# Attention scores six units ahead, probabilities normalised in place, and W3's low part on VectorE

### What does this kernel compute?

```python
q = jnp.einsum('bpm,hmd->bphd', fp8_round(query_input), fp8_round(W_Q)) + b_Q
k = jnp.einsum('bpm,hmd->bphd', fp8_round(key_input), fp8_round(W_K)) + b_K
v = jnp.einsum('bpm,hmd->bphd', fp8_round(value_input), fp8_round(W_V)) + b_V
scores = jnp.einsum('bqhd,bkhd->bhqk', q, k) / attn_scale
scores = jnp.where(causal[None, None], scores, jnp.float32(IGNORE))
pattern = jax.nn.softmax(scores, axis=-1)
z = jnp.einsum('bkhd,bhqk->bqhd', v, pattern)
out = jnp.einsum('bqhd,hdm->bqm', z, W_O) + b_O
...
h = jax.nn.silu(g) * v
eo = jnp.einsum('etf,ehf->eth', h, W3) + b3[:, None, :]
```

### What was edited?

Scores run six units ahead of the transposes in place of four. The two sets of four buffers (exponentials, normalised) become one set of eight, and GpSimd normalises in place; row minimum, sum and reciprocal have eight columns. A buffer comes free when its transposes are done. The four score banks stay. GpSimd's other work in a round stands two units later in its list. The subtraction that gives W3's low part moves from GpSimd to VectorE, in front of the reading of the gate product, and ScalarE rounds the fifth expert between the two x2 copies.

```diff
+LOOK = 6
+BUFS = 8
-        prob, pnorm = view(0, 4, SEQ), view(0, 4, SEQ)
-        smin, ssum, sinv = view(0, 4), view(0, 4), view(0, 4)
+        prob = view(0, BUFS, SEQ)
+        smin, ssum, sinv = view(0, BUFS), view(0, BUFS), view(0, BUFS)
...
-                    last = nc.tensor.transpose(PS[:, 4 + e, j * P:(j + 1) * P], pnorm[:, u % 4, j * P:(j + 1) * P], ident)
+                    last = nc.tensor.transpose(PS[:, 4 + e, j * P:(j + 1) * P], prob[:, u % BUFS, j * P:(j + 1) * P], ident)
...
-                    if u + 4 < UNITS or r.ahead:
-                        scores(r, u + 4)
+                    if u + LOOK < UNITS or r.ahead:
+                        scores(r, u + LOOK)
...
-                wait_past(act, g_n, r.i, UNITS, u - 3)
+                wait_past(act, p_t, r.i, UNITS, u - BUFS + 1)
                 act.wait_ge(d_min, at(r.i, UNITS, u + 1))
-                A(prob[:, u % 4, 0:n], PS[:, u % 4, 0:n], ACT.Exp, bias=smin[:, u % 4:u % 4 + 1], scale=-1.0,
-                  accum_out=ssum[:, u % 4:u % 4 + 1]).then_inc(a_e, 1)
+                b = u % BUFS
+                A(prob[:, b, 0:n], PS[:, u % 4, 0:n], ACT.Exp, bias=smin[:, b:b + 1], scale=-1.0,
+                  accum_out=ssum[:, b:b + 1]).then_inc(a_e, 1)
...
             for _, job, k in epilogue().table:
                 read(epilogue(), job, k)
-            for e in range(NE // 2, NE):
+                if (job, k) == ("x2T", 0):
+                    round_w3(NE // 2)
+            for e in range(NE // 2 + 1, NE):
                 round_w3(e)
...
-                    if u + 2 < UNITS or r.ahead:
-                        row_inv(r, u + 2)
+                    if u + LOOK - 2 < UNITS or r.ahead:
+                        row_inv(r, u + LOOK - 2)
...
-                    if u + 4 < UNITS or r.ahead:
-                        row_min(r, u + 4)
+                    if u + LOOK < UNITS or r.ahead:
+                        row_min(r, u + LOOK)
...
+            def w3_rest(e):
+                part = slice(e * FC * DIM, (e + 1) * FC * DIM)
+                ve.wait_ge(r_w3h, e + 1)
+                V.tensor_tensor(w3L[:, part], w3_raw[:, part], w3H[:, part].bitcast(F32), ALU.subtract).then_inc(r_w3l, 1)
...
             for _, job, k in r.table:
+                if job == "gate":
+                    for e in range(NE):
+                        w3_rest(e)
                 read(r, job, k)
...
-                    G.tensor_scalar(pnorm[:, u % 4, 0:n], prob[:, u % 4, 0:n], sinv[:, u % 4:u % 4 + 1], 1.0,
-                                    ALU.mult, ALU.mult).then_inc(g_n, 1)
-                    if r.tail and u == 12:
+                    b = u % BUFS
+                    G.tensor_scalar(prob[:, b, 0:n], prob[:, b, 0:n], sinv[:, b:b + 1], 1.0, ALU.mult, ALU.mult).then_inc(g_n, 1)
+                    if r.tail and u == 14:
                         out_rstd(r)
...
-            for e in range(NE):
-                part = slice(e * FC * DIM, (e + 1) * FC * DIM)
-                po.wait_ge(r_w3h, e + 1)
-                G.tensor_tensor(w3L[:, part], w3_raw[:, part], w3H[:, part].bitcast(F32), ALU.subtract).then_inc(r_w3l, 1)
```

More of the change, by code:

```diff
@@ L235, in decoder_kernel @@
         V_s = view(0, 2, TT, P)
-        prob, pnorm = view(0, 4, SEQ), view(0, 4, SEQ)
-        smin, ssum, sinv = view(0, 4), view(0, 4), view(0, 4)
+        prob = view(0, BUFS, SEQ)
+        smin, ssum, sinv = view(0, BUFS), view(0, BUFS), view(0, BUFS)
         PT = [view(0, TT, SEQ) for _ in range(4)]
         wO_raw = PT[0].rearrange("p a b -> p (a b)").rearrange("p (a b) -> p a b", b=DIM)
-        stage_w = [prob.rearrange("p a b -> p (a b)"), pnorm.rearrange("p a b -> p (a b)")]
+        stage_w = [prob[:, n * BUFS // 2:(n + 1) * BUFS // 2].rearrange("p a b -> p (a b)") for n in range(2)]
         w1_sb, w2_sb = view(1, NE * DC * FF), view(1, NE * DC * FF)
@@ L621, in _ @@
                 product(prologue(), job, k)
-            for u in (0, 2):
+            for u in range(0, LOOK, 2):
                 scores(prologue(), UNITS + u)
@@ L768, in run @@
                           PS[:, 4, 0:(t + 1) * P].rearrange("p (a b) -> p a b", b=P), ACT.Copy).then_inc(a_t, 1)
-                    if u + 4 < UNITS or r.ahead:
-                        exps(r, u + 4)
+                    if u + LOOK < UNITS or r.ahead:
+                        exps(r, u + LOOK)
                     for job, k in r.slot(u - 2):
@@ L784, in _ @@
                     k_exp_relu(prologue(), k)
-            for u in range(4):
+            for u in range(LOOK):
                 exps(prologue(), UNITS + u)
@@ L947, in row_min @@
                 ve.wait_ge(p_s, at(r.i, UNITS, u + 1))
-                V.tensor_reduce(smin[:, u % 4:u % 4 + 1], PS[:, u % 4, 0:n], AX_X, ALU.min).then_inc(d_min, 1)
+                V.tensor_reduce(smin[:, u % BUFS:u % BUFS + 1], PS[:, u % 4, 0:n], AX_X, ALU.min).then_inc(d_min, 1)
             def row_inv(r, u):
                 ve.wait_ge(a_e, at(r.i, UNITS, u + 1))
-                V.reciprocal(sinv[:, u % 4:u % 4 + 1], ssum[:, u % 4:u % 4 + 1]).then_inc(d_inv, 1)
+                V.reciprocal(sinv[:, u % BUFS:u % BUFS + 1], ssum[:, u % BUFS:u % BUFS + 1]).then_inc(d_inv, 1)
             def z_rest(r, p):
@@ L1055, in _ @@
                     V.tensor_scalar(wQ, wQ, -1.0 / HD ** 0.5, None, ALU.mult).then_inc(s_wscaled, 1)
-            for u in range(4):
+            for u in range(LOOK):
                 row_min(r, UNITS + u)
-            for u in range(2):
+            for u in range(LOOK - 2):
                 row_inv(r, UNITS + u)
@@ L1317, in run @@
                     wait_alone(po, d_inv, at(r.i, UNITS, u + 1))
-                    G.tensor_scalar(pnorm[:, u % 4, 0:n], prob[:, u % 4, 0:n], sinv[:, u % 4:u % 4 + 1], 1.0,
-                                    ALU.mult, ALU.mult).then_inc(g_n, 1)
-                    if r.tail and u == 12:
+                    b = u % BUFS
+                    G.tensor_scalar(prob[:, b, 0:n], prob[:, b, 0:n], sinv[:, b:b + 1], 1.0, ALU.mult, ALU.mult).then_inc(g_n, 1)
+                    if r.tail and u == 14:
                         out_rstd(r)
[L1322 to L1328, removed]
+                    if u in range(26, 30):
+                        x1_plus_bias(r, u - 26)
+                    if r.ahead and u in range(36, 40):
+                        x_plus_bias(r, u - 36)
+                    if r.ahead and u in range(40, 44):
+                        context_add(r, u - 40)
+                    if r.ahead and u == 45:
                         lin_rstd(r)
-                    if r.ahead and u in (50, 51):
-                        context_subtract(r, 2 * u - 100)
-                        context_subtract(r, 2 * u - 99)
+                    if r.ahead and u in (52, 53):
+                        context_subtract(r, 2 * u - 104)
+                        context_subtract(r, 2 * u - 103)
             for n in range(TT):
```

### What does the profiler show before the change?

The page is one execution under the profiler, slowest core; times in us unless marked ns, Lnnn a source line. Parts: engine busy times, 40 slices in busy tenths (PEclk is TensorE's granted clock), DMA queues, the critical chain, the costliest instruction groups (busy, mean ns, idle before and its releaser), DMA issues.

```text
span 1612.0 us, 31156 instructions
## 1 busy us (share of the span) xinstructions
PE 1339.6 (83%) x8670; PEld 878.0 (54%) x8671; DVE 1067.5 (66%) x2702; ACT 672.7 (42%) x1803; POOL 630.7 (39%) x1028
## 2 busy tenths in 40 slices
PE   4589999899799799899889898832999999999920
PEld 2355665575576476576566565531566666665610
DVE  5767667567667667757756766568566666666647
ACT  1356555546545546636645656521111111111122
POOL 1134325324424424423523524344344444444445
PEclk9799999999999999999999999965999999999965
DMA  4200000000000000000000000533111111111156
GB/s 149 82 1 14 27 14 15 29 14 14 29 14 14 29 14 15 28 2 27 28 3 27 1 1 14 181 136 142 42 46 46 47 48 46 46 46 46 46 195 234
DMA packets 48990, 78.65 MB, mean 49 GB/s; under 512 B 6736, under 2 KB 29776, under 8 KB 48464
## 3 DMA queue, kind: packets, MB, share of 16 engines
q1 hardware_dynamic: 41936, 58.04, 10.7%
q0 software_dynamic: 6912, 18.88, 3.7%
HBM read 59.22 MB, written 17.69 MB: 48 GB/s over the span
## 4 chain that ended last, share of the span: by engine, by line
PE 67%; DVE 14%; issue 8%; ACT 3%; POOL 3%; DMA 3%; SPq 1%; DVEq 0%; POOLq 0%; ACTq 0%
PE PS L659 15%; PE PS L592 9%; PE PS L682 7%; PE PS L570 6%; PE PS L580 6%; PE PS L510 6%; PE PS L453 3%; PE PS L501 2%; PE PS L673 2%; PE PS L573 2%; PE PS L446 2%; PE PS L474 2%; DMA arena<-x_rows 2%; DVE w3H L956 2%; PE PS L488 2%
## 5 line engine op out<-in xcount | busy, mean ns | idle before, releaser
L1318 POOL TENSOR_SCALAR arena<-arena 128x512 f32<-128x512 f32 (+3 forms) x512 | 274.7, 541 | 495.7 <-DVE arena L952 491.8
L748 ACT ACTIVATE arena<-PS,arena 128x512 f32<-128x512 f32 (+3 forms) x512 | 269.4, 529 | 151.6 <-DVE arena L948 143.4
L948 DVE TENSOR_REDUCE arena<-PS 128x1 f32<-128x512 f32 (+3 forms) x512 | 243.2, 478 | 51.0 <-PE PS L573 50.9
L659 PE MATMUL PS<-arena 128*128 x572 | 270.8, 596 | 0.7 <-DVE arena L1186 0.7
L580 PE MATMUL PS<-cst,arena 128*128 128x128 f32 x1280 | 216.5, 283 | 39.1 <-POOL arena L1318 31.4
L570 PE MATMUL PS<-w3L 64*128 64x512 f32 (+3 forms) x1536 | 190.8, 354 | 18.1 <-issue 16.9
L767 ACT ACTIVATE arena<-PS 128x512 f32<-128x512 f32 (+3 forms) x256 | 112.3, 439 | 183.8 <-PE PS L580 182.2
L580 PEld LDWEIGHTS PS<-cst,arena 128*128 128x128 f32 x1280 | 145.2, 145 | 71.0 <-POOL arena L1318 43.4
L826 ACT ACTIVATE hTH<-PS 128x512 fp32r<-128x512 f32 x71 | 42.4, 597 | 323.7 <-PE PS L673 323.7
L570 PEld LDWEIGHTS PS<-w3L 64*128 64x128 f32 x1536 | 116.4, 188 | 79.9 <-issue 59.0
L592 PE MATMUL PS<-arena 128*64 128x512 f32 (+3 forms) x1024 | 156.9, 448 | 1.8 <-DVE w3L L866 1.1
(11 more groups left out here) (158 smaller groups left out, 2277.8 us busy)
## 6 DMA issues: line engine op xcount, KB each, us to landing
arena<-expert_rows SPq DMA_DIRECT2D x16, 512.0 KB, 4.1
arena<-in_xT SPq DMA_DIRECT2D x8, 512.0 KB, 3.6
arena<-in_cT SPq DMA_DIRECT2D x8, 512.0 KB, 4.8
arena<-in_x SPq DMA_DIRECT2D x8, 512.0 KB, 3.5
x_rows<-arena SPq DMA_DIRECT2D x8, 512.0 KB, 3.2
arena<-in_W3T SPq DMA_DIRECT2D x1, 4096.0 KB, 14.8
arena<-in_W1T SPq DMA_DIRECT2D x4, 1024.0 KB, 17.7
arena<-in_b SPq DMA_DIRECT2D x2, 2048.0 KB, 10.3
```

Source lines behind the costliest of these rows:

```text
L659: last = mm(PS[:, bank + h, :], xgT[:, h, k * P:(k + 1) * P], w_e[:, k * FF:(k + 1) * FF], start=k == 0, stop=k == DC - 1)
L748: A(prob[:, u % 4, 0:n], PS[:, u % 4, 0:n], ACT.Exp, bias=smin[:, u % 4:u % 4 + 1], scale=-1.0, accum_out=ssum[:, u % 4:u % 4 + 1]).then_i ...
L948: V.tensor_reduce(smin[:, u % 4:u % 4 + 1], PS[:, u % 4, 0:n], AX_X, ALU.min).then_inc(d_min, 1)
L1318: G.tensor_scalar(pnorm[:, u % 4, 0:n], prob[:, u % 4, 0:n], sinv[:, u % 4:u % 4 + 1], 1.0, ALU.mult, ALU.mult).then_inc(g_n, 1)
```

### What were the times without the change?

| | us |
|---|---|
| median of 3 runs | 1621.2 (1620.19 to 1624.54) |
| the profiled execution | 1613.79, span 1612.0 |
| busy TensorE / VectorE / ScalarE / GpSimd | 1339.6 / 1067.5 / 672.7 / 630.7 |
| mean granted TensorE clock, share of full | 0.935 |
| last x2 transposes, their copies, the gate product (busy, in the stretch from 1055 to 1090 us) | 2.2, 1.2, 3.6 |

### What was expected?

TensorE was taken to bound the eight attention rounds, and VectorE's chain the part between rounds and experts. 1621.2 us less 18 for the rounds less 9 for the tail gave 1594 us, range 1580 to 1608.

### Faster or slower?

Faster: a run takes 2.5% less time than it did.

The changed kernel takes 1581.65 us (median of 4, 1580.68 to 1584.35), the kernel before 1622.1 us beside it. The ratio is 0.9753, 95% interval 0.9734 to 0.9771: 40 us, or 2.5%, faster. From the start of the first probability transposes to the end of the last, the rounds take 963.7 us in the trace before (75.17 to 1038.89) and 937.1 after (78.69 to 1015.83): 26.6 us.

A forecast was written before the change was run, and what follows sets the result against it.

The forecast's parts named there:

- TensorE's waits for GpSimd were the loss of the rounds: Attention rounds: probability transposes hold 39.1 us of TensorE's idle time, 31.4 of it ended by GpSimd's normalisation.
- two more units between the scores and the transposes end these waits: Attention rounds: normalisation, not shortened, gets two more units, one TensorE loop step, so most of 31.4 us should go.
- some of the 31.4 us would turn into other waits, 18 us gained: Attention rounds: part of the saved time becomes waits for VectorE and ScalarE, whose order is unchanged, leaving about 18 us.
- the tail gives 8.8 us: Between rounds and experts: VectorE's normalisations and comparisons give 11.8 us back, its added subtractions cost about 3, net 8.8.
- the time that the eight subtractions add: Tail: VectorE's eight W3 subtractions, 1.26 us each, 10.1 in all, some 7.0 hidden beside other work, about 3 added.
- The other side: Rounds and routing: score-bank waits erase the rounds' gain, subtractions take 2.4 us each; near 1627 us, chance of slower 0.04.

The follow-up runs named there:

- the attention part alone: The changed kernel with W3's subtraction put back on GpSimd and ScalarE's rounding in its old order: 1594.36 us, 28.2 us under the kernel before.

### Why was the prediction right in time and wrong in cause?

Main cause: GpSimd works in the order of its list, and in the kernel before its side jobs (bias additions, variances, the context's subtraction) stood at places where they had to wait for VectorE or TensorE; the normalisations behind them, ready before (by 3.4 us at one such place in the trace), waited too, and TensorE's transposes for those. The change moves the side jobs two units later. That alone, in the kernel before, took it to 1594.84 us, 27.5 of the 40 us; the changed kernel with the side jobs put back took 1623.2 us, no gain. Moving W3's subtraction to VectorE alone gave 11.3 us. How the 27.5 us divide among the side jobs was not run.

- **That TensorE's waits for GpSimd were the loss of the rounds** was right in the main. The transposes waited 31.4 us for the normalised tiles; with the side jobs alone moved they waited 10.5, and the kernel gained 27.5 us. Where the side jobs have their new places little is left to gain there: the changed kernel with look-ahead four took 1585.1 us, and 1581.62 when its transposes didn't wait for the normalisation at all.
- **That two more units between the scores and the transposes end these waits** is the step that failed. With the look-ahead back at four the changed kernel took 1585.1 us; the intervals of the two overlap, so the 3.4 us between them are not told from nothing. With look-ahead six, its buffers and the side jobs at their old places it took 1623.2 us, 12 us more than W3's move with look-ahead four (1611.28). An earlier reciprocal does not help a normalisation that stands behind a job that waits for something else; in that run GpSimd stood 12.18 us at one bias addition, against 4.71 us at the same place in the kernel before, and the transposes waited 47.7 us. TensorE's idle time in the rounds was no longer for that (94.0 us against 95.5), but it spent more of them at 1.2 GHz (75.6 us against 41.1) and was busy 14.6 us longer. The two-unit shift of the side jobs was in the diff and was passed over as a consequence of the look-ahead, while it is the cause.
- **That some of the 31.4 us would turn into other waits, 18 us gained,** had the wrong size: the attention part alone gave 28.2 us. Other waits did grow, those of the transposes for VectorE's copies from 6.8 to 14.4 us and those of the key projections for GpSimd from nothing to 8.1. The sum counted idle time alone. With the side jobs alone moved TensorE's idle time in the rounds fell by 14.3 us in the traces, and its busy time by another 8.0; in the changed kernel the 512-column matmuls alone took 26.4 us in place of 33.0, because the granted clock no longer fell while they ran. That term was put at nothing. What else shortened the busy time stays open.
- **That the tail gives 8.8 us** was right in mechanism, and small: 11.2 us in the traces, 11.3 by the run of it alone. The row normalisations gave 9.48 - 1.38 = 8.1 us and the comparisons 4.1, against 11.8 forecast for both; a conversion beside them went from 0.79 to 0.23. The term most off is the time that the eight subtractions add: they took 1.22 us each, near the 1.26 estimated, but ended at 1048.01 us, only 1.8 us after the gate product (1046.24), instead of 3.
- **The other side (TensorE waits at the four score banks instead, and slow subtractions stand in front of routing; 1627 us)** did not come: the subtractions took 1217 ns each with GpSimd out of the way, and the idle time before the scores was 16.9 us before and 18.1 after, of which waits for the exponential ended 0.4.

The median, 1581.65 us, lies 12 us under the point forecast and just inside the range of 1580 to 1608: about 10 us of that from the rounds and 2.5 from the tail, mis-sized in the same direction. That it lies inside is luck as far as the rounds go: the look-ahead, to which the 18 us were credited, gave no gain that is clear of noise, and a part of the diff that was not priced gave them.

### What carries over to other kernels?

When a wait is put down to an engine that is idle most of the time, look at that engine's own timeline just before: an instruction that waits there for a third engine holds up everything behind it. Move such a side job to where its data is ready before asking for deeper buffers or look-ahead; here a few changed unit numbers gave what the look-ahead was meant to give, and look-ahead (with its buffers) without them cost 12 us. Read TensorE's busy time and granted clock beside its waits: in the traces here a part of the gain, and all of that loss, stood there and not in the idle time. And price every moved line of a diff, also those that look like bookkeeping.

### What did the runs show of the hardware?

GpSimd can hold VectorE up to an extent that the shapes don't tell. In the kernel before, four row normalisations of VectorE (256 columns) and four of GpSimd's subtractions (1024 columns) ran from 1061.8 to 1071.4 us in step, one to one: 2.43 us each on VectorE, 9.38 us for the four on GpSimd. Without GpSimd's the same row normalisation took 408 to 410 ns, while the transfers went on (193 GB/s from 1035 to 1055 us in the changed kernel). GpSimd was not slowed: its subtractions took 2.34 to 2.38 us there, and 2.36 and 2.34 us from 1076.1 to 1080.7 us, where VectorE stood idle at first and then ran only short operations. The Trainium skill, in SBUF — State Buffer, section Who interferes with whom, says that VectorE in a two-port mode, or with two SBUF inputs against a GpSimd instruction that reads SBUF, contends for a shared port pair, and that the one that doesn't get it fully blocks for a whole instruction. The trace agrees for the comparisons, which have two inputs in SBUF: 2.46 us beside GpSimd's 2.38, and 0.43 without. For the row normalisations, with one such input, 2.43 us fits a two-port mode, but no row shows their mode.

GpSimd took its list strictly in order: with the tile's reciprocal there at 363.06 us it stood idle until 365.77 at the job ahead. The Trainium skill says the same in Perfetto Trace Analysis, section Tensor Engine Instruction: ScalarE, VectorE and GpSimd are strict FIFO.
